# A graph layer on one core: a Silu one turn later behind another ScalarE copy, an epsilon moved from GpSimd to ScalarE, and a sort's small additions moved from VectorE to GpSimd

## The chip, the cores and the metric

The kernel runs on one core of a Trainium2 chip. The metric is the device time of one launch in microseconds (us); lower is better. Times are medians of several runs. The profile is of one execution: its *span* runs from the first to the last instruction that the trace holds.

The core's engines work beside each other, each through its own list of instructions in order: TensorE (PE; its loading of weights is shown apart as PEld), VectorE (DVE), ScalarE (ACT) and GpSimd (POOL). SyncE (SP) issues DMAs. An instruction can wait for a semaphore that an instruction on another engine counts up; all that stands behind it on its engine then waits too.

## The reference

3125 nodes of 256 values, 50000 edges sorted by target `dst`, one weight per edge. In short:

```python
xn  = layernorm(x)
# edges: a message from both ends and the weight, two layers with a layer norm between
msg = silu(concat(xn[src], xn[dst], weight) @ mW1 + mb1)
msg = silu(layer_norm(msg, ln_g, ln_b) @ mW2 + mb2)
agg = segment_sum(msg, src, num_segments=3125)
gnn = xn + silu(concat(xn, agg) @ uW1 + ub1) @ uW2 + ub2
x   = x + gnn + linear_attention(xn)          # 8 heads of 64
x   = x + mixture_of_experts(layernorm(x))    # 8 experts, 2 per node
```

The edges are summed by `src`, while they come sorted by `dst`.

## The kernel before

**Stages.** Up to about 56 us the edges are counted per block of nodes (a block is the 125 nodes with one index modulo 25). Then a *sort stage* brings the edges into an order by block of `src`: 16 groups, each with one turn of one-hot products, chunks of 4 edges, and a scatter of the chunks to DRAM by indirect DMA. Beside it the rows of x are normalized and turned, and the table of `dst` rows is made. From about 165 us the table of `src` rows is made (25 tiles), from about 190 us the attention's keys and values (25 tiles). The sorted list is read back, the mixing matrices are made, and from about 342 us the *edge loop* runs. Behind it come node update, routing, experts and the sum.

**A group of the sort.** DVE writes one-hot tiles in bf16 (`lane_hot_e`, L1585; `place_hot`, L1587; six products `place_val`, L1590). PE multiplies them (L906), ACT copies the result out of PSUM into `pieces` (L1272) and the middle field into `sort_sb` (L1273). DVE function `land` (L1566 to L1577) adds pieces to the two other fields of `sort_sb` (L1569 to L1571), and adds two parts of a chunk number from PSUM, which PE made with 7 small matmuls (L912), to `chunk_to` (L1575, L1577). POOL then scatters the group with 7 indirect DMAs (L729). `land(g - 1)` stands on DVE behind the tiles of group g. SP reads the sorted list back (L572) when all 112 scatters have landed; ACT is its first reader (L1314).

**The edge loop.** 424 tiles of 128 edges are taken two at a time as 212 *units*. In every *turn* n each engine works on several units, each at another step of the way:

- POOL gathers the `dst` rows of later units by indirect DMA into `msg1` (L763), two units at a time (a *pair*, four DMAs).
- PE makes the `src` part with one-hot weights (`pre`, L1069). DVE adds it to the gathered rows (`pre_sb`, L1747). ACT takes the Silu in place (L1360): this is `msg1` of unit n.
- DVE takes sums and squares (`est`, L1742, unit n-1). For each pair POOL adds epsilon (`nw_v`, L748), takes the power -1/2 (`nw_y`, L750), and DVE makes the shift (`nw_b`, L1715).
- ACT normalizes (`msg1n`, L1348, unit n-5). PE turns it (L840, unit n-6). ACT copies the turned rows (`msg1T_hi`, L1341) and DVE takes what the copy left (`msg1T_lo`, L1734).
- PE multiplies by the second layer's weights (L1052 to L1057, unit n-7), ACT takes the Silu (`msg2`, L1355), PE sums over edges of a node (L1079, unit n-8) and DVE adds that to `agg` (L1725, two per turn).

The order within a turn is the order in which `edge_step` is written for each engine. Turns 20 to 199 are a hardware loop with ten turns in its body; those ahead of it and behind it are written out. Before, ACT's turn is: copy of turned rows (n-6), normalize (n-5), second Silu (n-7), first Silu (n). In the trace's rows below, `msg_t` stands for both `msg1` and `msg2`, since numbers of names are left out; the line tells them apart.

## Time and profile before

| what | value |
|---|---|
| time, median of 3 runs | 1443.81 us (1443.05 to 1444.3) |
| profiled execution, time | 1444.18 us |
| profiled execution, span | 1442.4 us |
| PE busy | 1285.0 us, 89% |
| DVE busy | 1158.9 us, 80% |
| ACT busy | 896.9 us, 62% |
| POOL busy | 859.3 us, 60% |

The shares are means over all stages; no engine's share says what bounds a stage. What ends each engine's waits in a stage says it. Between 380 and 1025 us the loop runs without a change in its rhythm, which makes that stretch the one to read.

### The profile page before, as it was taken

How to read it: one execution, taken by the hardware profiler on the slowest of the kernel's cores; microseconds unless marked ns; L12 is line 12 of the kernel's file. 1: busy time of each engine (PE TensorE's matmuls, PEld its weight loads, DVE VectorE, ACT ScalarE, POOL GpSimd, SP SyncE). 2: the span in 40 equal slices, each digit the busy share in tenths (PEclk: the TensorE clock that was granted, in tenths of full speed). 3: DMA queues.
4: the chain of work that ended last, by engine and by line, in shares of the span. 5: the costliest groups of instructions: out<-in, count | busy, mean ns of one | idle time of the engine just before them, and what ended most of it. 6: DMA issues, size and time to landing. Idle time of an engine off the chain costs nothing.

```text
span 1442.4 us, 31995 instructions
## 1 busy us (share of the span) xinstructions
PE 1285.0 (89%) x8639; PEld 1105.7 (77%) x8640; DVE 1158.9 (80%) x2784; ACT 896.9 (62%) x1796; POOL 859.3 (60%) x960
## 2 busy tenths in 40 slices
PE   2678899996999999999999999999998946999990
PEld 1466778886988888888888888888886745888890
DVE  6999778725999999999999999999973788666662
ACT  0867444523777777777777777777763544666660
POOL 2188773034877777777777777777710014777761
PEclk7589999996999999999999999999999968999995
DMA  3911100021333333333333333333560162444448
GB/s 119 192 32 44 33 13 21 1 67 58 97 106 98 95 96 99 92 95 95 99 93 102 98 96 92 97 97 95 87 190 1 43 252 68 76 76 71 75 59 281
DMA packets 69786, 129.87 MB, mean 90 GB/s; under 512 B 22626, under 2 KB 43424, under 8 KB 69095
## 3 DMA queue, kind: packets, MB, share of 16 engines
q0 software_dynamic: 35408, 74.18, 21.3%
q1 hardware_dynamic: 33538, 51.70, 12.1%
q10 hardware_dynamic: 780, 3.24, 0.6%
q8 instruction: 31, 0.51, 0.2%
q14 instruction: 29, 0.24, 0.1%
HBM read 103.71 MB, written 25.22 MB: 89 GB/s over the span
## 4 chain that ended last, share of the span: by engine, by line
PE 33%; DVE 28%; issue 18%; ACT 11%; DVEq 6%; DMA 3%; ACTq 1%; POOLq 0%; SPq 0%
DVE msg_t L1747 8%; ACT msg1T_hi_t L1341 7%; PE ps L840 4%; DVEq L1725 3%; DVE place_val_t L1590 3%; DVE agg_t L1725 2%; PE ps L1180 2%; DVE est L1742 2%; DVE lane_hot_e_t L1585 2%; PE ps L1209 2%; PE ps L1211 2%; PE ps L1210 2%; PE ps L1181 2%; PE ps L1182 2%; PE ps L1110 2%
## 5 line engine op out<-in xcount | busy, mean ns | idle before, releaser
L763 POOL DMA_INDIRECT msg_t<-dst_table,stage_idx x424 | 412.6, 973 | 122.1 <-issue 120.6
L1360 ACT ACTIVATE msg_t<-msg_t 128x512 f32<-128x512 f32 x212 | 134.0, 632 | 186.9 <-DVE msg_t L1747 186.9
L1052 PE MATMUL ps<-w_hi_t,msg1T_hi_t 128*128 128x256 f32 x848 | 239.1, 304 | 0.0
L1348 ACT ACTIVATE msg1n_t<-msg_t,nw_b,nw_y 128x256 f32<-128x256 f32 x424 | 228.9, 589 | 0.0
L1053 PE MATMUL ps<-w_lo_t,msg1T_hi_t 128*128 128x256 f32 x848 | 221.7, 283 | 0.0
L1079 PE MATMUL ps<-msg_t,hot_t 128*125 128x256 f32 x848 | 217.5, 378 | 0.0
L1734 DVE SCALAR_TENSOR_TENSOR msg1T_lo_t<-ps,msg1T_hi_t 128x512 fp32r<-128x512 f32 x212 | 146.7, 692 | 49.4 <-ACT msg1T_hi_t L1341 47.8
L1725 DVE TENSOR_TENSOR agg_t<-agg_t,ps 125x256 f32 x424 | 175.4, 414 | 7.5 <-PE ps L1079 3.4
L1057 PE MATMUL ps<-w_hi_t,msg1T_lo_t 128*128 128x256 f32 x848 | 170.9, 283 | 0.0
L1053 PEld LDWEIGHTS ps<-w_lo_t,msg1T_hi_t 128*128 128x128 f32 x848 | 163.0, 192 | 0.0
L1052 PEld LDWEIGHTS ps<-w_hi_t,msg1T_hi_t 128*128 128x128 f32 x848 | 161.6, 191 | 0.0
L840 PEld LDWEIGHTS ps<-ident,msg1n_t 128*128 128x128 f32 x848 | 90.4, 142 | 84.1 <-ACT msg1n_t L1348 75.2
L1079 PEld LDWEIGHTS ps<-msg_t,hot_t 128*125 128x125 f32 x848 | 144.3, 187 | 13.1 <-ACT msg_t L1355 0.2
L729 POOL DMA_INDIRECT sorted_edges<-sort_sb_t,chunk_to x112 | 129.6, 1157 | 37.3 <-issue 33.8
L1742 DVE BATCH_NORM_STATS2 est<-msg_t 128x6 f32<-128x512 f32 x212 | 148.5, 701 | 2.1 <-ACT msg_t L1360 2.1
L840 PE MATMUL ps<-ident,msg1n_t 128*128 128x128 f32 x848 | 139.9, 288 | 6.5 <-ACT msg1n_t L1348 3.3
L1747 DVE TENSOR_TENSOR msg_t<-ps,msg_t 128x512 f32<-128x512 f32 x212 | 143.1, 675 | 2.3 <-PE ps L1069 2.3
L1057 PEld LDWEIGHTS ps<-w_hi_t,msg1T_lo_t 128*128 128x128 f32 x848 | 131.9, 191 | 0.0
L1355 ACT ACTIVATE msg_t<-ps 128x512 f32<-128x512 f32 x212 | 123.0, 580 | 3.2 <-PE ps L1057 3.2
L1341 ACT ACTIVATE msg1T_hi_t<-ps 128x512 fp32r<-128x512 f32 x212 | 123.0, 580 | 3.2 <-PE ps L840 3.2
L1069 PE MATMUL ps<-src_hi_t,hotT_t 127*128 x424 | 114.3, 290 | 8.4 <-DVE hotT_t L1707 8.4
L831 POOL DMA_INDIRECT total<-slot_z,to_row x56 | 88.5, 1581 | 48.9 <-ACT slot_z L1432 43.8
(373 smaller groups left out, 3052.4 us busy)
## 6 DMA issues: line engine op xcount, KB each, us to landing
near_rows<-row_list SPq DMA_DIRECT2D x42, 320.0 KB, 3.4
w_sb_t<-in_L_ffn_W_dram SPq DMA_DIRECT2D x16, 512.0 KB, 8.5
msg_t<-dst_table,stage_idx POOLq DMA_INDIRECT x424, 2.8
res_t<-in_x_dram SPq DMA_DIRECT2D x1, 3125.0 KB
total<-zero_chunks_t SPq DMA_DIRECT2D x1, 3125.0 KB, 27.0
dst_table<-dst_stage SPq DMA_DIRECT2D x25, 125.0 KB
xm_table<-xm_t POOLq DMA_DIRECT2D x5, 625.0 KB, 7.4
sum_a_t<-total SPq DMA_DIRECT2D x5, 625.0 KB, 10.8
```

The lines of the kernel that those rows point to most:

```text
L763: pool.indirect_dma_start(out=msg1[:, k, j, :], out_offset=None, in_=dst_table, in_offset=bass.IndirectOffsetOnAxis(stage_idx[:, G * k + j ...
L840: return pe.transpose(out_, in_, ident[0:rows, 0:rows])
L1052: pe.matmul(o[j], part(msg1T_hi, j, c), w2_hi[:, c, :], start=(c == 0), stop=False)
L1053: pe.matmul(o[j], part(msg1T_hi, j, c), w2_lo[:, c, :], start=False, stop=False)
L1057: m = pe.matmul(o[j], part(msg1T_lo, j, c), w2_hi[:, c, :], start=False, stop=(c == KD - 1))
L1079: m = pe.matmul(bank(7 * (kl % 2), D, rows=NP, first=j * D), hot[:, kl % 2, j, 0:NP], msg2[:, kl % 2, j, :], start=True, stop=True)
L1341: A(msg1T_hi[:, kl % 2], bank(3 + kl % 2), ACT.Copy, bias=1.0 / ROOT_D).then_inc(msg1T_sb, 1)
L1348: m = A(msg1n[:, (kl + 1) % 2, j, :], msg1[:, kk, j, :], ACT.Identity, bias=nw_b[:, kk, j:j + 1], scale=nw_y[:, kk, j:j + 1])
L1725: dve.tensor_tensor(a, a, bank(7 * ((k + 1) % 2), D, rows=NP, first=j * D), ALU.add).then_inc(sum_sb, 1)
L1734: dve.scalar_tensor_tensor(msg1T_lo[:, k % 2], bank(3 + k % 2), 1.0 / ROOT_D, msg1T_hi[:, k % 2].bitcast(F32), ALU.add, ALU.subtract).then ...
L1742: dve.bn_stats(est_pairs[:, kk, :], msg1[:, kk].rearrange("p j n -> p n j")).then_inc(spread_ok, 1)
L1747: dve.tensor_tensor(v, bank(1 + k % 2), v, ALU.add).then_inc(pre_sb, 1)
```

## The change

1. **First Silu.** On ACT the first Silu is taken in turn n for unit n-1, not n, and stands right behind the copy of turned rows, not at the turn's end.
2. **Epsilon.** The tensor `eps_sum` and POOL's addition go. ACT adds the epsilon: in every second turn, at its end, one Copy of 128x4 with a bias, from `est` to `nw_v`, behind a wait for the second unit's `est` and one for the power of the pair before. POOL's power waits for it (`var_ok`).
3. **Sort.** The three additions of `land` go to POOL (new semaphore `landed`), ahead of three scatters of earlier groups each time; the other scatters, 70 of 112, follow after the last group. The chunk number's two parts are added up in PSUM by PE (14 matmuls of one column for 7 of two), and DVE is left with one addition. ACT's next but one copy into `pieces`, DVE's `src_lo` and SP's rows of bias wait for `landed`.
4. Two semaphores behind the loop become one (`softmax_ok`).

```diff
@@ GpSimd, sort
+            def land(g):
+                in_chunks = lambda t: t.rearrange("p (j c) -> p j c", c=CHUNK)
+                pool.wait_ge(sort_ok, g + 1)
+                st.did(pool.tensor_tensor(part_w[:, g % 2], pieces[:, g % 2, 3], pieces[:, g % 2, 4], ALU.add))
+                st.did(pool.tensor_tensor(sort_sb[:, g, :, :, 0], in_chunks(pieces[:, g % 2, 0]), in_chunks(pieces[:, g % 2, 1]),
+                                          ALU.add))
+                st.join()
+                pool.tensor_tensor(sort_sb[:, g, :, :, 2], in_chunks(part_w[:, g % 2]), in_chunks(pieces[:, g % 2, 5]), ALU.add)\
+                    .then_inc(landed, 1)
...
+            BESIDE = 3
             for g in range(GROUPS):
...
+                land(g)
+                for q in range(BESIDE * g - BESIDE, BESIDE * g):
+                    if q >= 0:
+                        scatter(q // RUNS, q % RUNS)
+            for q in range(BESIDE * GROUPS - BESIDE, GROUPS * RUNS):
+                scatter(q // RUNS, q % RUNS)
@@ VectorE, sort
-            def land(g):
...
+            def chunk_places(g):
                 dve.wait_ge(chunk_ps, g + 1)
...
+                dve.tensor_tensor(chunk_to[:, g], bank(4 + g % 2, RUNS), run_row[:], ALU.add).then_inc(chunk_ok, 1)
@@ GpSimd, edge loop
-                pool.wait_ge(spread_ok, m + 2)
+                pool.wait_ge(var_ok, pair + 1)
                 if not isinstance(free, int) or free > 0:
                     pool.wait_ge(msg1n_sb, free)
-                st.did(pool.tensor_tensor(nw_v[:], est[:, k:k + 2, :, 2], eps_sum[:].rearrange("p (a b) -> p a b", b=G), ALU.add))
-                st.join()
@@ ScalarE, edge loop
                     A(msg1T_hi[:, kl % 2], bank(3 + kl % 2), ACT.Copy, bias=1.0 / ROOT_D).then_inc(msg1T_sb, 1)
+                m_ = n - 1
+                if here(m_, UNITS):
+                    act.wait_ge(pre_sb, m_ + 1)
+                    v = msg1[:, (k - 1) % TURN].rearrange("p j n -> p (j n)")
+                    A(v, v, ACT.Silu).then_inc(msg1_sb, 1)
...
-                if here(n, UNITS):
-                    act.wait_ge(pre_sb, n + 1)
-                    v = msg1[:, k].rearrange("p j n -> p (j n)")
-                    A(v, v, ACT.Silu).then_inc(msg1_sb, 1)
+                m_ = n - 2
+                if k % 2 == 0 and here(m_, UNITS):
+                    slot = (k - 2) % TURN
+                    act.wait_ge(spread_ok, m_ + 2)
+                    after(act, pow_ok, m_ // 2 if isinstance(m_, int) else pairs + (k - 2) // 2)
+                    A(nw_v[:], est[:, slot:slot + 2, :, 2], ACT.Copy, bias=D * EPS).then_inc(var_ok, 1)
```

ACT in the body of the edge loop, before: one turn and the next turn's first instructions (here names keep their numbers: `msg1_t`, `msg2_t`).

```order
L1341 ACTIVATE msg1T_hi_t_133<-ps 128x512 [waits msg2_ps,msg1T_ps]
L1345 REGISTER_ALU
L1348 ACTIVATE msg1n_t_132<-msg1_t_128,nw_b_243,nw_y_242 128x256 [waits msg1T_ps,rstd_ok]
L1348 ACTIVATE msg1n_t_132<-msg1_t_128,nw_b_243,nw_y_242 128x256
L1355 ACTIVATE msg2_t_135<-ps 128x512 [waits sum_ps,msg2_ps]
L1358 REGISTER_ALU
L1360 ACTIVATE msg1_t_128<-msg1_t_128 128x512 [waits pre_sb]
```

ACT at the same place now, a turn that has the epsilon:

```order
L1356 ACTIVATE msg1T_hi_t_133<-ps 128x512 [waits msg2_ps,msg1T_ps]
L1359 REGISTER_ALU
L1361 ACTIVATE msg1_t_128<-msg1_t_128 128x512 [waits pre_sb]
L1368 ACTIVATE msg1n_t_132<-msg1_t_128,nw_b_241,nw_y_240 128x256 [waits msg1T_ps,rstd_ok]
L1368 ACTIVATE msg1n_t_132<-msg1_t_128,nw_b_241,nw_y_240 128x256
L1375 ACTIVATE msg2_t_135<-ps 128x512 [waits sum_ps,msg2_ps]
L1382 ACTIVATE nw_v_242<-est_239 128x4 [waits pow_ok,spread_ok]
```

The first Silu (on `msg1_t`) went from the end of the turn to second place, and `nw_v` stands at the end in its stead.

DVE in the sort stage before, one group from its last products to the next group's one-hot tile:

```order
L1590 TENSOR_TENSOR place_val_t<-place_hot_t,edge_h_t 125x13x56 x5
L1599 TENSOR_TENSOR xnT_lo_t<-ps,xnT_hi_t 128x2x125 [waits xnT_sb] x2
L1569 TENSOR_TENSOR sort_sb_t<-pieces_t 128x28 [waits sort_ok]
L1570 TENSOR_TENSOR part_w_t<-pieces_t 128x28
L1571 TENSOR_TENSOR sort_sb_t<-part_w_t,pieces_t 128x28 [waits dve_step]
L1575 TENSOR_TENSOR run_to<-ps,run_row 128x7 [waits chunk_ps]
L1577 TENSOR_TENSOR chunk_to<-ps,run_to 128x7 [waits dve_step]
L1585 TENSOR_TENSOR lane_hot_e_t<-pair_iota_t,edge_h_t 125x3328 [waits sort_ps]
```

POOL in the sort stage now, one group and the start of the next:

```order
L727 TENSOR_TENSOR part_w_t<-pieces_t 128x28 [waits sort_ok]
L728 TENSOR_TENSOR sort_sb_t<-pieces_t 128x28
L731 TENSOR_TENSOR sort_sb_t<-part_w_t,pieces_t 128x28 [waits pool_step]
L737 DMA sorted_edges<-sort_sb_t,chunk_to 41472x12 [waits chunk_ok,landed] x3
L727 TENSOR_TENSOR part_w_t<-pieces_t 128x28 [waits sort_ok]
```

Of DVE's five small additions one is left, between `xnT_lo` and `lane_hot_e`; three stand on POOL, in front of three scatters where seven stood.

## Rows read from the trace of the kernel before

**Rows 1.** Busy us (and count) of PE, PEld, DVE, ACT, POOL, 380 to 1025 us
```profile
380.00:1025.00 645.00, 641.81 (x4519) 558.94 (x4517) 600.95 (x1413) 485.24 (x942) 493.56 (x604) 1.00 0.33 97
```

**Rows 2.** One line's instructions: count, duration ns min/median/max, first and last start us
```profile
L1747 DVE TENSOR_TENSOR msg_t<-ps,msg_t x212: 666/675/692, 342.4 to 1059.2; 128x512 f32<-128x512 f32 x106
```

**Rows 3.** Groups by line, 380 to 1025 us: busy us, mean ns, idle before
```profile
L1734 DVE SCALAR_TENSOR_TENSOR msg1T_lo_t<-ps,msg1T_hi_t 128x512 fp32r<-128x512 f32 x189 | 130.8, 692 | 42.9 <-ACT msg1T_hi_t L1341 41.6
...
L763 POOL DMA_INDIRECT msg_t<-dst_table,stage_idx x377 | 366.7, 973 | 106.8 <-issue 105.9 <-ACT msg1n_t L1348 0.9
L750 POOL TENSOR_TENSOR nw_y<-nw_v,minus_half 128x4 f32<-128x4 f32 x95 | 100.1, 1054 | 7.7
L748 POOL TENSOR_TENSOR nw_v<-est,eps_sum 128x4 f32<-128x4 f32 x94 | 19.2, 205 | 36.6 <-DVE est L1742 28.4 <-POOL stage_idx L758 7.3
L758 POOL CAST stage_idx<-recs_t 128x8 int32 (+3 forms) x38 | 7.9, 207 | 0.1
...
L1360 ACT ACTIVATE msg_t<-msg_t 128x512 f32<-128x512 f32 x188 | 118.8, 632 | 159.7 <-DVE msg_t L1747 159.7
...
L840 PEld LDWEIGHTS ps<-ident,msg1n_t 128*128 128x128 f32 x756 | 79.2, 140 | 74.7 <-ACT msg1n_t L1348 66.5 <-DVE msg1T_lo_t L1734 8.2
```

**Rows 4.** Timeline of DVE, one turn: start us, us, what [idle before <-releaser]
```profile
706.41 0.68 DVE L1747 TENSOR_TENSOR msg_t<-ps,msg_t 128x512 f32<-128x512 f32 x1
...
708.27 0.69 DVE L1734 SCALAR_TENSOR_TENSOR msg1T_lo_t<-ps,msg1T_hi_t 128x512 fp32r<-128x512 f32 x1 [0.27 <-ACT msg1T_hi_t L1341]
708.88 0.41 DVE L1725 TENSOR_TENSOR agg_t<-agg_t,ps 125x256 f32 x1
709.21 0.70 DVE L1742 BATCH_NORM_STATS2 est<-msg_t 128x6 f32<-128x512 f32 x1
709.83 0.67 DVE L1747 TENSOR_TENSOR msg_t<-ps,msg_t 128x512 f32<-128x512 f32 x1
```

**Rows 5.** Timeline of ACT, the same turn
```profile
707.12 0.63 ACT L1360 ACTIVATE msg_t<-msg_t 128x512 f32<-128x512 f32 x1 [0.83 <-DVE msg_t L1747]
707.66 0.58 ACT L1341 ACTIVATE msg1T_hi_t<-ps 128x512 fp32r<-128x512 f32 x1
708.14 1.08 ACT L1348 ACTIVATE msg1n_t<-msg_t,nw_b,nw_y 128x256 f32<-128x256 f32 x2
```

**Rows 6.** Timeline of PE, one unit turned, one turn earlier
```profile
705.86 0.66 PE L840 MATMUL ps<-ident,msg1n_t 128*128 128x128 f32 x4
```

**Rows 7.** Timeline of ACT, one small instruction of the attention stage
```profile
277.21 0.31 ACT L1307 ACTIVATE kv_ss<-kv_ss,eps_col 125x16 f32<-125x16 f32 x1 [0.80 <-DVE kv_ss L1631]
```

**Rows 8.** Timeline of DVE, one group of the sort stage
```profile
122.04 0.19 DVE L1569 TENSOR_TENSOR sort_sb_t<-pieces_t 128x28 f32<-128x28 f32 x1
...
122.65 0.17 DVE L1577 TENSOR_TENSOR chunk_to<-ps,run_to 128x7 int32<-128x7 f32 x1
122.73 1.88 DVE L1585 TENSOR_TENSOR lane_hot_e_t<-pair_iota_t,edge_h_t 125x3328 bf16<-125x3328 bf16 x1
...
125.10 2.78 DVE L1590 TENSOR_TENSOR place_val_t<-place_hot_t,edge_h_t 125x728 bf16<-125x728 bf16 x6
...
129.13 1.88 DVE L1585 TENSOR_TENSOR lane_hot_e_t<-pair_iota_t,edge_h_t 125x3328 bf16<-125x3328 bf16 x1
```

**Rows 9.** Timeline of PE, the same group's products
```profile
121.53 2.07 PE L906 MATMUL ps<-place_val_t,lane_hot_e_t 125*128 125x168 bf16 x25 [1.30 <-DVE place_val_t L1590]
```

**Rows 10.** Timelines of DVE and POOL, the sort's second group
```profile
63.50 5.48 DVE L1590 TENSOR_TENSOR place_val_t<-place_hot_t,edge_h_t 125x728 bf16<-125x728 bf16 x6
...
64.18 2.53 POOL L722 TENSOR_TENSOR mw_lo_t<-mw_sb,mw_hi_t 128x1024 fp32r<-128x1024 f32 x1 [4.23 <-ACT mw_hi_t L1266]
66.69 1.00 POOL L723 TENSOR_TENSOR bw_cut<-bw,bw_cut 4x256 fp32r<-4x256 f32 x1
```

**Rows 11.** Timelines of POOL and ACT: last scatter, first reader of the sorted list
```profile
233.61 0.98 POOL L729 DMA_INDIRECT sorted_edges<-sort_sb_t,chunk_to  x1 [0.30 <-issue]
...
284.75 0.87 ACT L1314 ACTIVATE side_w_t<-table_in_t 106x512 fp32r<-106x512 f32 x1
```

More of the change, by code:

```diff
@@ L203, in gps_layer @@
         place_hot = sort_use("place_hot_t", [128, GP, PLACES, 2], BF16)
-        part_w = sort_use("part_w_t", [128, PLACES], F32)
+        part_w = at("part_w_t", [128, 2, PLACES], F32, "work", 15872)
         pieces = sort_use("pieces_t", [128, 2, PIECES, PLACES], F32)
@@ L407, in gps_layer @@
             "reached_ok", "sort_in", "sort_ps", "sort_ok", "chunk_ps", "chunk_ok"))
-        scattered, table_ps = sem("scattered"), sem("table_ps")
+        scattered, landed, table_ps = sem("scattered"), sem("landed"), sem("table_ps")
         table_sb, side_out, xnT_lo_ok, w_hi_ok, w_lo_ok = (sem(n) for n in (
@@ L583, in _ @@
             sp.wait_ge(chunk_ok, GROUPS)
-            sp.wait_ge(chunk_ps, GROUPS)
+            sp.wait_ge(landed, GROUPS)
             sp.wait_ge(zeros_out, 16)
@@ L724, in _, with scatter @@
             pool.wait_ge(zeros_out, 16)
-            for g in range(GROUPS):
-                pool.wait_ge(sort_ok, g + 1)
-                pool.wait_ge(chunk_ok, g + 1)
-                for j in range(RUNS):
-                    pool.indirect_dma_start(
-                        out=sorted_edges, out_offset=bass.IndirectOffsetOnAxis(chunk_to[:, g, j:j + 1], 0),
-                        in_=sort_sb[:, g, j].rearrange("p c f -> p (c f)"), in_offset=None).then_inc(scattered, 16)
+            def land(g):
[7 more added lines that the diff above has]
+                    .then_inc(landed, 1)
+            def scatter(g, j):
+                pool.wait_ge(landed, g + 1)
+                pool.wait_ge(chunk_ok, g + 1)
+                pool.indirect_dma_start(
+                    out=sorted_edges, out_offset=bass.IndirectOffsetOnAxis(chunk_to[:, g, j:j + 1], 0),
+                    in_=sort_sb[:, g, j].rearrange("p c f -> p (c f)"), in_offset=None).then_inc(scattered, 16)
+            BESIDE = 3
+            for g in range(GROUPS):
+                land(g)
[4 more added lines that the diff above has]
+                scatter(q // RUNS, q % RUNS)
             pool.wait_ge(table_sb, LOADS)
@@ L771, in edge_pair @@
                     stage(ahead, slot % TURN, i + slot // TURN)
-                roots(m, k, ahead + 2 - TURN)
+                roots(m // 2 if isinstance(m, int) else TURN // 2 * i + k // 2, k, ahead + 2 - TURN)
                 for q in range(2):
@@ L911, in _ @@
                 for j in range(RUNS):
-                    m = pe.matmul(bank(4 + g % 2, 2, first=2 * j), reached[0:NB + 1, g % 2, j * 128:j * 128 + 128],
-                                  group_h[0:NB + 1, g, :], start=True, stop=True)
+                    for h in range(2):
+                        m = pe.matmul(bank(4 + g % 2, 1, first=j), reached[0:NB + 1, g % 2, j * 128:j * 128 + 128],
+                                      group_h[0:NB + 1, g, h:h + 1], start=(h == 0), stop=(h == 1))
                 m.then_inc(chunk_ps, 1)
@@ L1270, in _ @@
                 act.wait_ge(sort_ps, g + 1)
-                after(act, chunk_ok, g - 1)
+                after(act, landed, g - 1)
                 A(pieces[:, g % 2].rearrange("p v t -> p (v t)"), bank(g % 2, PIECES * PLACES), ACT.Copy)
@@ L1416, in _ @@
                 copy_xm(t, t // 4 + 1)
-            act.wait_ge(gap_ok, 1)
-            A(wtmp[0:NP], wtmp[0:NP], ACT.Exp).then_inc(exp_ok, 1)
+            act.wait_ge(softmax_ok, GAP_OK)
+            A(wtmp[0:NP], wtmp[0:NP], ACT.Exp).then_inc(softmax_ok, 1)
             act.wait_ge(w2_in, 16 * NE)
@@ L1601, in _ @@
                 if g:
-                    land(g - 1)
-            land(GROUPS - 1)
+                    chunk_places(g - 1)
+            chunk_places(GROUPS - 1)
             dve.wait_ge(zeros_out, 16)
             dve.wait_ge(total_zero, 16)
+            dve.wait_ge(landed, GROUPS)
             heads = wkvT[:].rearrange("p k (h d) -> p (k h) d", d=HD)
```

27 lines of the change are left out of this document (7 added, 20 removed).

## The prediction, made before the changed kernel was run

> **What bounds the kernel now.** I read the busy times of a stretch first. Between 380 and 1025 us the edge loop fills 645 us, and PE, DVE, POOL and ACT are busy for 642, 601, 494 and 485 of them [rows 1]. PE looks like the bound, but its busy time is modelled, so I went on to what ends the waits. In the groups by line, ACT's first Silu stands 188 times in these 645 us, so a turn takes 3.43 us, and before each ACT idles 0.85 us (159.7 / 188) for DVE's addition; DVE idles 0.23 us (42.9 / 188) for ACT's copy of turned rows; PE idles 0.40 us (74.7 / 188), nearly always for ACT's normalizing [rows 3]. Three engines that all wait for each other are paced by a ring, and the timelines show it. DVE's addition runs from 706.41 to 707.09; ACT's Silu starts at 707.12; the copy behind it ends at 708.24; DVE's `msg1T_lo` starts at 708.27, `agg` at 708.88, `est` at 709.21, and the next addition at 709.83 [rows 4, 5]. The ring is 3.42 us long, which is the turn. No data ties the Silu to the copy, since they belong to different units: only ACT's order does, because the Silu stands ahead of the next turn's copy.
>
> **The first Silu.** Now the copy stands ahead of the Silu, and the Silu works on a unit whose addition DVE ended in the turn before. So the ring is cut. What is late next is asked at each place that could wait:
>
> - `est` still needs the Silu in the same DVE turn. From the copy's start, the Silu may start after 0.48 us (707.66 to 708.14) and ends 0.63 us later, at 1.11; `est` comes up at 0.58 + 0.03 + 0.61 + 0.33 = 1.55 [rows 4, 5]. It doesn't wait, by 0.44 us.
> - Copy, Silu, normalizing, PE's turning and the next copy make a ring of their own: 0.48 + 0.54 + 1.08 + 0.66 and two handovers of about 0.04, 2.84 us [rows 5, 6]. That is less than a turn.
>
> With no ring left as long as 3.42 us, the fullest engine sets the turn. Per turn, without the waits named: PE (645 - 74.7) / 188 = 3.03 us. DVE (645 - 42.9) / 188 = 3.20 us at most; an instruction that need not wait starts 0.08 us before the one ahead ends (708.88 against 708.96, [rows 4]), so 3.12 us at least. ACT (645 - 159.7) / 188 = 2.58 us [rows 3].
>
> **The epsilon.** It leaves POOL: 19.2 us of additions and the 36.6 us of idle time before them, most of it a wait for `est` that only a slower DVE caused. That leaves 589 us, 3.13 us a turn. The 7.7 us of idle time before the power hang on the addition and may go as well (3.09 us); on the other side the power now joins the 38 index casts, at up to 0.43 us each (7.3 us were put down to a cast in the trace, 17 times), which makes 3.22 us [rows 3]. On ACT the trace has no Copy of 128x4; the nearest instruction is one of 125x16 with 0.31 us [rows 7], and nothing excludes that it takes next to nothing. At 0.31 us in every second turn ACT has 2.74 us a turn, still far from the bound. Its wait for `est` makes a ring too: 0.70 + 0.31 + 0.58 + 0.61 + 0.33 and handovers, about 2.65 us, in every second turn. Behind it on ACT stands the next copy of turned rows, for which DVE waits. The power's result is due at DVE's `nw_b` about a turn later, and 0.31 + 1.05 us fit into a turn.
>
> So the new turn lies between POOL's 3.09 to 3.22 and DVE's 3.12 to 3.20 us. I take 3.16, the middle of both, 0.27 less than now. The turns from 380 us to the last addition at 1059.2 us [rows 2] number 679 / 3.43 = 198: **53 us less**. The bounds are 3.09 us (67 less) and, with a new wait on top, 3.30 us (26 less). The first dozen turns and the draining I count at nothing.
>
> **The sort.** DVE is back to back from one `lane_hot_e` at 122.73 to the next at 129.13 us, 6.40 us, and `land` takes 0.69 of them (122.04 to 122.73). One addition stays, 0.17 us long and 0.10 with overlap, so 0.59 us go, 15 times: 9 us at most [rows 8]. But POOL's additions run beside DVE's bf16 products now. How that goes stands in the second group: six products took 5.48 us instead of 2.78, while POOL ran two additions of 2.53 and 1.00 us [rows 8, 10]. DVE lost 2.70 us to 3.53 us of POOL. Three additions of some 0.20 us (POOL's smallest in the loop, [rows 3]) would so cost DVE 0.46 us if all meet products, and nothing if they meet its two instructions that read PSUM. At 0.26 us each and fully paid it would be 0.78 us, 3 us more than before over 15 groups. I take 0.2 us saved each, nearer to the clash, since `sort_ok` comes up when DVE is at its one-hot tiles: **3 us less**, bounds 9 less and 3 more.
>
> The Trainium skill, page "SBUF — State Buffer", section "Who interferes with whom", says that a VectorE instruction with two inputs in SBUF excludes a GpSimd one that reads SBUF, since its second input comes through an interface that both share. The second group agrees in kind (2.70 us lost to 3.53). By full exclusion three additions would cost 0.61 us against the 0.59 saved, and the sum would be 1391 us.
>
> At nothing I cost these. PE's seven more matmuls in a group: 25 take 2.07 us, so seven take at most 0.6 us, and PE idles 1.30 us before each group's products [rows 9]. The 70 scatters left over: at 0.98 + 0.30 us they take 90 us from about 158 us on, to 248 us, where they ended at 234.6; their first reader starts at 284.75 us [rows 11], so more than 30 us cover them. The last `landed`: POOL's three additions take as long as DVE's did, and DVE's next instruction waits for a later product anyway.
>
> **The sum.** The profiled execution took 1444.18 us, 0.4 above the median: 1444 - 53 - 3 = **1388 us**.
>
> **Rivals.**
>
> *A part of the gain is eaten by a new wait.* POOL reaches its upper bound of 3.22 us and also stands a little for ACT's `nw_v`, so that the turn is 3.25 to 3.35 us. For it: four engines then lie within 0.2 us of each other, and a jitter of one holds the others. Against it: their work is regular to a few ns. 198 x 0.13 = 26 us, and the sort 0 to 3: 1416 us, between 1402 and 1430.
>
> *All ends fall well.* DVE's 3.12 us holds and the sort saves all: 61 + 9, 1374 us.
>
> *The wait only moves.* If the Silu is done later than 1.55 us after the copy's start, DVE waits at `est` for what it waited for at `msg1T_lo`, and the turn is 3.43 us again: 1441 to 1444 us. The margin of 0.44 us speaks against it.
>
> *Slower: POOL stands behind ACT's queue.* `nw_v` is ACT's last instruction of a turn, behind the second Silu. POOL's pair is 2 x 3.15 = 6.3 us of work against 6.85 us now, so a wait of its power over 0.55 us in each pair makes the kernel slower. If the power waits out the second Silu (0.58 us) and `nw_v` (0.31 us), 0.89 us, the turn gets 0.17 us longer: 198 x 0.17 = 34 us, 1475 us with the sort's 3. Against it: gathers of the pair before fill POOL until then, and the wait shows only if they end early.
>
> **How the numbers follow.** Forecast (1375 to 1402 us) 0.58, a part eaten 0.24, all ends well 0.08, the wait only moves 0.05, slower 0.05. The range of 1372 to 1420 us leaves out the two last cases, the far half of the second and a little of the third, 0.18 or so. A measurement of this kernel can tell about 0.2% (3 us) from no change: faster 0.90, same 0.05, slower 0.05.
>
> **What the changed profile would show.** In the loop: ACT's Silu with hardly any idle time before it, DVE's `msg1T_lo` without its 0.23 us, and the distance between DVE's additions at 3.12 to 3.22 us. POOL should show gathers and powers with little but the 0.30 us of issue between them. If instead `est` waits for the Silu, the wait has moved; if the power waits for `nw_v` by more than 0.5 us a pair, the slower case is on. In the sort: distance of `lane_hot_e` between 5.8 and 6.6 us, with single products stretched where POOL adds. The forecast is wrong if the loop's turn is over 3.25 us, or if the stages between sort and loop come out longer because the list is read back late.

## The result and the profile after

The changed kernel takes 1395.1 us (median of 8 runs, 1391.7 to 1396.7), the kernel before 1443.5 us in the same comparison: a ratio of 0.966, with a 95% interval from 0.964 to 0.967, or 48 us less. The forecast was 56 us less, 1388 us, with a range of 1372 to 1420 us.

The profiled execution has a span of 1393.5 us, 48.9 less than before. Two stages hold all of that. The first row below, on VectorE's addition in the edge loop, answers to [rows 2]. The last addition comes 675.0 us after the first one (1010.3 - 335.3) instead of 716.8 (1059.2 - 342.4): 41.8 us from the loop. The loop also begins 7.1 us earlier: that comes from the stages ahead of it, the sort above all. What follows the last addition lasts 383.2 us in both.

One line's instructions of the changed kernel: count, ns min/median/max, first and last start:

```profile
L1761 DVE TENSOR_TENSOR msg_t<-ps,msg_t x212: 660/675/692, 335.3 to 1010.3; 128x512 f32<-128x512 f32 x106
```

Mean turns below are (last start - first start) / 211, the filling of the loop included: 3.40 us before, 3.20 us now. In the loop's even part a turn is 0.02 to 0.03 us longer than this mean, 3.43 us before and 3.22 now.

Groups by line of the changed kernel, 380 to 970 us, answering to [rows 3] (busy us, mean ns, idle before):

```profile
L777 POOL DMA_INDIRECT msg_t<-dst_table,stage_idx x367 | 356.4, 971 | 104.8 <-issue 104.5 <-ACT nw_v L1382 0.3
L1756 DVE BATCH_NORM_STATS2 est<-msg_t 128x6 f32<-128x512 f32 x183 | 127.9, 699 | 0.0
L1748 DVE SCALAR_TENSOR_TENSOR msg1T_lo_t<-ps,msg1T_hi_t 128x512 fp32r<-128x512 f32 x183 | 125.5, 686 | 1.8
L1361 ACT ACTIVATE msg_t<-msg_t 128x512 f32<-128x512 f32 x183 | 114.2, 624 | 0.0
L1356 ACT ACTIVATE msg1T_hi_t<-ps 128x512 fp32r<-128x512 f32 x184 | 110.1, 598 | 88.9 <-PE ps L854 87.4
L764 POOL TENSOR_TENSOR nw_y<-nw_v,minus_half 128x4 f32<-128x4 f32 x92 | 102.0, 1109 | 21.1 <-ACT nw_v L1382 13.2 <-POOL stage_idx L772 5.9
```

The old ring is gone: ACT's Silu has lost its 159.7 us of idle time, `msg1T_lo` has 1.8 us left of 42.9, and `est` waits for nothing. What has come in their place is ACT's copy (L1356), which waits 88.9 us for PE's turning of rows. So the engine to look at is PE. POOL isn't full: its powers wait 13.2 us in all for ScalarE's `nw_v`.

Timeline of PE in the changed kernel, a little over one turn (start us, us, what):

```profile
473.01 0.60 PE L854 MATMUL ps<-ident,msg1n_t 128*128 128x128 f32 x4
473.36 0.36 PE L1067 MATMUL ps<-w_hi_t,msg1T_hi_t 128*128 128x256 f32 x1
...
475.36 1.03 PE L1094 MATMUL ps<-msg_t,hot_t 128*125 128x256 f32 x4
476.23 0.60 PE L854 MATMUL ps<-ident,msg1n_t 128*128 128x128 f32 x4
```

A turn is 476.23 - 473.01 = 3.22 us, and no row of it has a bracket with idle time: PE goes from one matmul to the next without a wait. From 400 to 900 us every turn takes 3.22 us, from the first turning matmul to the next turn's. The parts are 0.35 us for the four turning matmuls, 2.00 from L1067 to L1094, and 0.87 for the two matmuls of L1094, which the trace shows as four passes. The forecast took PE's own work for 3.03 us and looked for the bound elsewhere.

In the sort stage, one group of VectorE and the joins on POOL beside it answer to [rows 8]:

```profile
116.36 1.88 DVE L1598 TENSOR_TENSOR lane_hot_e_t<-pair_iota_t,edge_h_t 125x3328 bf16<-125x3328 bf16 x1
...
118.72 2.93 DVE L1603 TENSOR_TENSOR place_val_t<-place_hot_t,edge_h_t 125x728 bf16<-125x728 bf16 x6
...
122.30 1.88 DVE L1598 TENSOR_TENSOR lane_hot_e_t<-pair_iota_t,edge_h_t 125x3328 bf16<-125x3328 bf16 x1
```

```profile
117.25 1.82 POOL L737 DMA_INDIRECT sorted_edges<-sort_sb_t,chunk_to  x1 [0.30 <-issue]
...
119.08 0.27 POOL L727 TENSOR_TENSOR part_w_t<-pieces_t 128x28 f32<-128x28 f32 x1
119.32 0.53 POOL L728 TENSOR_TENSOR sort_sb_t<-pieces_t 128x28 f32<-128x28 f32 x1
119.94 0.42 POOL L731 TENSOR_TENSOR sort_sb_t<-part_w_t,pieces_t 128x28 f32<-128x28 f32 x1
```

A group takes 122.30 - 116.36 = 5.94 us in place of 6.40. The clash is there, and it falls mostly on POOL: the three joins, which have 0.25 us each where VectorE rests (below, at 158.58), take 1.22 us here, while six products take 2.93 us in place of 2.78. VectorE pays 0.15 us a group. The third scatter of a group, which falls beside the one-hot tile, is stretched too: 1.82 us in place of 0.96. So POOL has no free time in a steady group: the joins follow 0.01 us after that scatter.

The end of the sort looks different. Timelines of ScalarE, VectorE, POOL and PE:

```profile
153.68 0.20 ACT L1288 ACTIVATE sort_sb_t<-ps 128x28 f32<-128x28 f32 x1
```

```profile
159.55 1.09 DVE L1623 TENSOR_TENSOR src_lo_t<-ps,src_hi_t 125x256 fp32r<-125x256 f32 x3 [5.48 <-POOL sort_sb_t L731]
```

```profile
155.05 0.98 POOL L737 DMA_INDIRECT sorted_edges<-sort_sb_t,chunk_to  x1 [0.45 <-POOL sort_sb_t L731]
...
158.58 0.25 POOL L727 TENSOR_TENSOR part_w_t<-pieces_t 128x28 f32<-128x28 f32 x1
```

```profile
160.03 0.58 PE L899 MATMUL ps<-mw_hi_t,xnT_hi_t 128*128 128x256 f32 x1 [2.15 <-DVE src_lo_t L1623]
```

The pieces of the last group are ready at about 153.9 us, but POOL still has three scatters of an earlier group ahead of their joins. In this execution VectorE waits 5.48 us for `landed`, and PE 2.15 us behind it.

### The profile page after: what moved, and what is told of

Same layout as the page of the kernel before. It is cut to its first block, busy times and chain, and to the rows that moved or that the text cites. A ratio compares the mean times of both kernels' runs of the same rounds, so it can differ in the third digit from the quotient of the medians.

```text
span 1393.5 us, 32243 instructions
## 1 busy us (share of the span) xinstructions
PE 1245.9 (89%) x8751; PEld 1121.9 (81%) x8752; DVE 1143.6 (82%) x2720; ACT 913.4 (66%) x1902; POOL 858.1 (62%) x901
## 4 chain that ended last, share of the span: by engine, by line
PE 77%; DVE 9%; POOL 4%; DMA 3%; issue 3%; ACT 2%; DVEq 0%; ACTq 0%; POOLq 0%; SPq 0%
PE ps L1094 13%; PE ps L854 10%; PE ps L1072 7%; PE ps L1067 7%; PE ps L1068 7%; PE ps L1084 7%; POOL sorted_edges L737 3%; PE ps L1195 2%; PE ps L1224 2%; PE ps L1226 2%; PE ps L1225 2%; PE ps L1196 2%; PE ps L1197 2%; PE ps L1125 2%; PE ps L1156 1%
## 5 line engine op out<-in xcount | busy, mean ns | idle before, releaser
L1067 PE MATMUL ps<-w_hi_t,msg1T_hi_t 128*128 128x256 f32 x848 | 239.4, 304 | 0.0
L1094 PE MATMUL ps<-msg_t,hot_t 128*125 128x256 f32 x848 | 217.5, 378 | 0.0
L1356 ACT ACTIVATE msg1T_hi_t<-ps 128x512 fp32r<-128x512 f32 x212 | 126.8, 598 | 107.1 <-PE ps L854 105.6
L1739 DVE TENSOR_TENSOR agg_t<-agg_t,ps 125x256 f32 x424 | 174.8, 412 | 17.4 <-issue 12.9
L1067 PEld LDWEIGHTS ps<-w_hi_t,msg1T_hi_t 128*128 128x128 f32 x848 | 162.3, 191 | 0.0
L1094 PEld LDWEIGHTS ps<-msg_t,hot_t 128*125 128x125 f32 x848 | 144.2, 187 | 13.1 <-ACT msg_t L1375 0.2
L737 POOL DMA_INDIRECT sorted_edges<-sort_sb_t,chunk_to x112 | 124.4, 1110 | 34.0 <-issue 29.6
L764 POOL TENSOR_TENSOR nw_y<-nw_v,minus_half 128x4 f32<-128x4 f32 x106 | 117.5, 1109 | 38.1 <-ACT nw_v L1382 29.5
L854 PE MATMUL ps<-ident,msg1n_t 128*128 128x128 f32 x848 | 128.8, 275 | 3.4 <-ACT msg1n_t L1368 3.4
L854 PEld LDWEIGHTS ps<-ident,msg1n_t 128*128 128x128 f32 x848 | 106.5, 142 | 25.7 <-ACT msg1n_t L1368 4.3
```

What stands on the lines that cost most here:

```text
L737: pool.indirect_dma_start(out=sorted_edges, out_offset=bass.IndirectOffsetOnAxis(chunk_to[:, g, j:j + 1], 0), in_=sort_sb[:, g, j].rearran ...
L854: return pe.transpose(out_, in_, ident[0:rows, 0:rows])
L1067: pe.matmul(o[j], part(msg1T_hi, j, c), w2_hi[:, c, :], start=(c == 0), stop=False)
L1094: m = pe.matmul(bank(7 * (kl % 2), D, rows=NP, first=j * D), hot[:, kl % 2, j, 0:NP], msg2[:, kl % 2, j, :], start=True, stop=True)
L1739: dve.tensor_tensor(a, a, bank(7 * ((k + 1) % 2), D, rows=NP, first=j * D), ALU.add).then_inc(sum_sb, 1)
```

## The experiments

Each kernel ran in a comparison with the kernel before; times of different comparisons are set against each other by their ratio to it.

**The Silu alone.** The kernel before with one step moved on ScalarE:

```diff
                     A(msg1T_hi[:, kl % 2], bank(3 + kl % 2), ACT.Copy, bias=1.0 / ROOT_D).then_inc(msg1T_sb, 1)
+                m_ = n - 1
+                if here(m_, UNITS):
+                    act.wait_ge(pre_sb, m_ + 1)
+                    v = msg1[:, (k - 1) % TURN].rearrange("p j n -> p (j n)")
+                    A(v, v, ACT.Silu).then_inc(msg1_sb, 1)
...
-                if here(n, UNITS):
-                    act.wait_ge(pre_sb, n + 1)
-                    v = msg1[:, k].rearrange("p j n -> p (j n)")
-                    A(v, v, ACT.Silu).then_inc(msg1_sb, 1)
```

> The kernel before with the first Silu moved behind the copy, epsilon and sort as before. Theory 1: the ring is cut, and the loop then stands at the next fullest engine. That is not PE, whose own work I now read as 3.22 us a turn, but POOL with the epsilon still on it: (645 - 28.4) / 188 = 3.28 us a turn. 198 turns x 0.15 = 29 us less than before, about 1414 us. Theory 2: PE's 3.22 us alone sets the loop, the epsilon is idle time, and the Silu's move has the whole gain of the loop: about 42 us less, 1402 us. Theory 3: the wait only moved until the epsilon went too: turn 3.42, about 1443 us.

It took 1404.0 us, a ratio of 0.975 (0.972 to 0.978): 36 us less. Its additions and its POOL groups, 380 to 970 us:

```profile
L1748 DVE TENSOR_TENSOR msg_t<-ps,msg_t x212: 660/671/693, 338.2 to 1019.2; 128x512 f32<-128x512 f32 x106
```

```profile
L763 POOL DMA_INDIRECT msg_t<-dst_table,stage_idx x365 | 355.7, 975 | 101.4 <-issue 99.3 <-DVE est L1743 1.8 <-ACT msg1n_t L1353 0.3
L750 POOL TENSOR_TENSOR nw_y<-nw_v,minus_half 128x4 f32<-128x4 f32 x91 | 94.5, 1039 | 7.4
L748 POOL TENSOR_TENSOR nw_v<-est,eps_sum 128x4 f32<-128x4 f32 x91 | 18.7, 206 | 6.6 <-POOL stage_idx L758 2.9 <-ACT msg1n_t L1353 0.9
```

The loop lasts 681.0 us, 35.8 less than before, so the Silu's move has most of the gain. The epsilon's wait for `est` has gone with the ring, from 36.6 us of idle time to 6.6, without the epsilon having moved. POOL hardly waits for another engine any more (1.8 and 0.3 us before gathers, some 1 us before the epsilon), so it is nearly full. But it doesn't set most turns: of the 181 turns of these 590 us, counted by the first turning matmul, 153 take 3.22 us, which is PE's own work as in the changed kernel. The longer ones, up to 3.93 us, come at most twice in ten turns and make the mean 3.25. So theory 2 has the bound of most turns right, and theory 1 the fact that something is left for the epsilon, though with 3.28 us a turn too much. What makes the longer turns isn't shown; with the epsilon moved they are gone.

**The epsilon alone.** The kernel before with the epsilon on ScalarE, at the turn's end behind the Silu (and with the two semaphores behind the loop made one):

```diff
                     A(v, v, ACT.Silu).then_inc(msg1_sb, 1)
+                m_ = n - 2
+                if k % 2 == 0 and here(m_, UNITS):
+                    slot = (k - 2) % TURN
+                    act.wait_ge(spread_ok, m_ + 2)
+                    after(act, pow_ok, m_ // 2 if isinstance(m_, int) else pairs + (k - 2) // 2)
+                    A(nw_v[:], est[:, slot:slot + 2, :, 2], ACT.Copy, bias=D * EPS).then_inc(var_ok, 1)
```

> The kernel before with the epsilon alone moved to ScalarE, as the last instruction of every second turn, behind the first Silu, which stays where it was. Theory 1: the ring of 3.42 us is uncut, and the new instruction of 0.20 us now stands in it between the Silu and the copy of turned rows, in every second turn: some 0.15 / 2 us a turn, up to 15 us more, 1443 to 1459 us. Rival: POOL's relief is a gain of its own, 12 us less (3.28 to 3.22 us a turn), 1431 us.

It took 1453.2 us, a ratio of 1.008 (1.005 to 1.010): about 11 us more. ScalarE's timeline in it:

```profile
705.14 0.63 ACT L1356 ACTIVATE msg_t<-msg_t 128x512 f32<-128x512 f32 x1 [0.83 <-DVE msg_t L1749]
705.68 0.19 ACT L1362 ACTIVATE nw_v<-est 128x4 f32<-128x4 f32 x1
705.78 0.58 ACT L1337 ACTIVATE msg1T_hi_t<-ps 128x512 fp32r<-128x512 f32 x1
```

The small instruction begins 0.10 us before the copy, between the Silu and the copy, in every second turn: 0.05 us a turn, 198 x 0.05 = 10 us. The ring was the bound, and whatever is put into it is paid, while POOL's relief counts for nothing.

**The sort alone.** All parts of the change that concern the sort, and the edge loop as before (the two edits above taken back).

> The kernel before with the sort part alone (pieces joined on GpSimd, chunk places by matmul, scatters three a group, the two waits on landed); the edge loop as before. Theory 1: the parts add up, and this one gives the 7.1 us by which the loop started earlier: 1436 us. Rival: 3 us as forecast, and the rest of the 7 us in the changed kernel came from elsewhere: 1440 us. In its trace a steady group takes 5.93 us instead of 6.40, and VectorE waits some 5 us for the last join on POOL.

It took 1437.9 us against 1441.6, a ratio of 0.9967 (0.9953 to 0.9981): 2.7 to 6.8 us less. The additions of its loop:

```profile
L1758 DVE TENSOR_TENSOR msg_t<-ps,msg_t x212: 660/674/691, 335.8 to 1052.9; 128x512 f32<-128x512 f32 x106
```

The loop is as long as before (717.1 us) and starts 6.6 us earlier than in the profile before. So the sort's edits do nothing to the loop and bring its start forward. But some of those 6.6 us are no gain of the sort edits. In the profile before, VectorE stood still once, beside a PE at half its clock:

```profile
89.38 0.74 DVE L1599 TENSOR_TENSOR xnT_lo_t<-ps,xnT_hi_t 128x250 fp32r<-128x250 f32 x2 [1.92 <-ACT xnT_hi_t L1285]
```

```profile
84.00:88.00 4.00, 4.00 (x22) 3.11 (x20) 3.42 (x8) 1.75 (x5) 3.23 (x3) 0.50 0.05 12
```

The 0.50 is the granted clock, 1.2 GHz, and PE is busy all of the 4 us; in the changed kernel the same stretch has 1.00. With the Silu alone, where the sort's code is unchanged, this stall is missing too and the loop starts at 338.2 us instead of 342.4. The kernel before itself ran, in this comparison, from 1439.6 us at a mean granted clock of 0.947 to 1448.0 us at 0.937. So executions differ by some us that no edit made, and two single traces can't show a difference of that size.

**The last joins first.** The changed kernel with the scatters that stood between the joins of the last two groups put behind them:

```diff
                 for q in range(BESIDE * g - BESIDE, BESIDE * g):
-                    if q >= 0:
+                    if q >= 0 and g < GROUPS - 2:
                         scatter(q // RUNS, q % RUNS)
-            for q in range(BESIDE * GROUPS - BESIDE, GROUPS * RUNS):
+            for q in range(BESIDE * (GROUPS - 3), GROUPS * RUNS):
```

> The changed kernel, but the joins of the last two groups stand ahead of the scatters that were queued between them (the scatters of those groups follow at the end). Theory: the 5.48 us in which VectorE waits at the end of the sort for GpSimd's last join are these scatters, and PE's source table waits 2.15 us behind it: 2 to 5 us less than the changed kernel, 1390 to 1393 us, with the wait at 1 us or less. Rival: something later takes the time up (the loop starts on a transfer or another engine's work), and it stays at 1395 us.

It took 1393.0 us, a ratio of 0.966 (0.964 to 0.968), the same as the changed kernel. VectorE's timeline, and the windows of 160 to 165 us, of the changed kernel and of this one (after the sum come the busy times of PE, PEld, DVE, ACT and POOL, then the granted clock):

```profile
158.30 0.96 DVE L1623 TENSOR_TENSOR src_lo_t<-ps,src_hi_t 125x256 fp32r<-125x256 f32 x2 [2.29 <-ACT src_hi_t L1308]
```

```profile
160.00:165.00 5.00, 4.97 (x28) 4.86 (x29) 4.71 (x8) 1.33 (x4) 3.78 (x5) 0.67 0.20 27
```

```profile
160.00:165.00 5.00, 4.05 (x34) 3.85 (x33) 4.44 (x8) 2.12 (x6) 3.78 (x5) 1.00 0.18 26
```

The wait for POOL is gone, PE has no gap and stays at its full clock. From the last one-hot tile to the loop it takes 187.8 us (148.0 to 335.8) instead of 189.3 (146.0 to 335.3), so 1.5 us come back, as before the change (187.7). But in this execution the sort began 0.6 us later, had a stall of 1.2 us early on and came out 1.9 us later, and over the runs the difference can't be told from nothing.

The wait isn't even there in every kernel with this sort. The next experiments on the loop leave the sort as the changed kernel has it. In the trace of the first of them, one matmul more, POOL is less late:

```profile
157.48 0.96 DVE L1625 TENSOR_TENSOR src_lo_t<-ps,src_hi_t 125x256 fp32r<-125x256 f32 x2 [2.29 <-ACT src_hi_t L1310]
```

VectorE waits 2.29 us, for ScalarE, as with the last joins first. So it does in two more of them (no low parts, PE's order), while it waits 5.5 us in the sort alone and without the weights' low part. The loop starts at 335.3 to 336.0 us in the three traces with the long wait and at 331.4 to 335.8 in the four without. What the wait costs stays open, then; it is 1.5 us only between the two traces set side by side above.

**One matmul more.** In the changed kernel, and by itself in the kernel before:

```diff
+                        if j == 0:
+                            pe.matmul(o[j], part(msg1T_hi, j, 0), w2_lo[:, 0, :], start=False, stop=False)
                         if j == 0:
                             pe.wait_ge(msg1T_lo_sb, m_ + 1)
```

> The changed kernel with one more PE matmul in every turn (the low part of one block of weights is added twice, so that the result is off by it). Theory 1: PE bounds the changed loop with 3.22 us of its own work; the matmul takes 0.12 us, the turn 3.34 us, and the kernel 212 x 0.12 = 25 us more, 1418 us. Theory 2, as forecast: PE has 3.03 us of work and POOL or VectorE sets 3.22 us; the matmul hides in the rest and the time stays at 1393 us.

> The kernel before with the same matmul more in every turn (the low part of one block of weights counted twice). Theory 1: PE's own work was 3.22 us in a ring of 3.42, so 0.12 us more hides: 1442 us, at most 3 us more. Rival: PE's busy time of 642 in 645 us was true and PE bounded the loop before as well: 25 us more, 1467 us.

The changed kernel came to 1419.2 us, a ratio of 0.985 (0.983 to 0.987), 28 us more than without the matmul by the two ratios; the kernel before to 1.002 (0.9996 to 1.004), no change that can be told. The additions of the one and the other:

```profile
L1763 DVE TENSOR_TENSOR msg_t<-ps,msg_t x212: 660/672/692, 331.5 to 1030.2; 128x512 f32<-128x512 f32 x106
```

```profile
L1749 DVE TENSOR_TENSOR msg_t<-ps,msg_t x212: 666/673/692, 346.5 to 1063.5; 128x512 f32<-128x512 f32 x106
```

(1030.2 - 331.5) / 211 = 3.31 us, 0.11 more than in the changed kernel; 717.0 / 211 = 3.40 us, the same as before the change. A matmul of 0.12 us is paid in full after the change and not at all before it. That settles the bound of the changed loop: PE.

**Less work for PE, then for VectorE too.** The changed kernel without the product of the weights' low part:

```diff
                             pe.matmul(o[j], part(msg1T_hi, j, c), w2_hi[:, c, :], start=(c == 0), stop=False)
-                            pe.matmul(o[j], part(msg1T_hi, j, c), w2_lo[:, c, :], start=False, stop=False)
```

> The changed kernel without the product of the weights' low part in the edge loop: four matmuls of 0.12 us less a turn (that part of the result is left out). Theory 1: PE then needs 2.74 us, and the turn falls to what the forecast took for the bound, VectorE's 3.12 to 3.20 or POOL's (359.4 + 105.6 + 102.0 + 7.4) / 184 = 3.12 us: 3.12 to 3.17 us, 10 to 20 us less, 1373 to 1384 us. Theory 2: POOL or VectorE sets 3.22 us already, and the time stays at 1393 us.

It took 1379.1 us, a ratio of 0.957 (0.955 to 0.959), 13 us less than the changed kernel, and its additions run from 336.0 to 996.6 us, 3.13 us a turn. Theory 1 holds: without PE the forecast's floor of about 3.15 us shows. Which engine makes it? The next kernel also leaves out `msg1T_lo` on VectorE and its product on PE:

```diff
-                        if j == 0:
-                            pe.wait_ge(msg1T_lo_sb, m_ + 1)
-                        for c in range(KD):
-                            m = pe.matmul(o[j], part(msg1T_lo, j, c), w2_hi[:, c, :], start=False, stop=(c == KD - 1))
...
-                    dve.scalar_tensor_tensor(msg1T_lo[:, k % 2], bank(3 + k % 2), 1.0 / ROOT_D, msg1T_hi[:, k % 2].bitcast(F32),
-                                             ALU.add, ALU.subtract).then_inc(msg1T_lo_sb, 1)
```

> The changed kernel without either low part in the edge loop: neither the product of the weights' low part nor VectorE's low part of the turned rows and its product (these parts of the result are left out). PE needs some 2.3 us a turn then, VectorE about 3.15 - 0.61 = 2.5, ScalarE 2.7. Theory 1: behind PE, GpSimd's gathers and powers are the floor, 3.12 us a turn by its rows, and VectorE only stood as full beside it: 3.12 to 3.15 us, 1370 to 1379 us, hardly less than without the weights' low part alone. Theory 2: VectorE set the 3.15 us and GpSimd's rows hide waits: the turn falls to 2.8 us or so, 1310 us.

It took 1382.9 us, a ratio of 0.958 (0.954 to 0.961), and its additions run from 335.1 to 1001.5 us, 3.16 us a turn. The windows of 380 to 960 us of this kernel, and POOL's gathers in them:

```profile
380.00:960.00 580.00, 501.99 (x2918) 386.85 (x2917) 481.43 (x1184) 479.63 (x1000) 468.58 (x492) 0.99 0.36 104
```

```profile
L777 POOL DMA_INDIRECT msg_t<-dst_table,stage_idx x364 | 364.0, 1000 | 100.9 <-issue 87.5 <-ACT nw_v L1377 9.1 <-ACT msg1n_t L1363 4.3
```

VectorE's busy time fell to 481 of 580 us, and the loop gained nothing. POOL waits for ScalarE for only some 15 us of the 580; the rest is gathers, powers, casts and the issue between them, 3.11 us a turn. So GpSimd stands as the second bound, some 0.07 us a turn under PE. That is read from its rows, since no kernel here made GpSimd faster. VectorE, which the forecast set beside it, isn't the bound there.

**PE's order.** The two matmuls that sum a unit (L1094) moved to the start of the next turn, with one turning matmul between them:

```diff
-                        m = pe.matmul(bank(7 * (kl % 2), D, rows=NP, first=j * D), hot[:, kl % 2, j, 0:NP], msg2[:, kl % 2, j, :],
+                        m = pe.matmul(bank(7 * (ks % 2), D, rows=NP, first=j * D), hot[:, ks % 2, j, 0:NP], msg2[:, ks % 2, j, :],
                                       start=True, stop=True)
...
+                        c, j = turns.pop(0)
+                        m = turn(bank(3 + kl % 2, 128, first=c * UE + j * 128),
+                                 msg1n[:, kl % 2, j, c * 128:c * 128 + 128], 128)
```

> The changed kernel with PE's order in the edge loop changed: the two matmuls that sum a unit stand at the start of the next turn, and the first of the four turning matmuls stands between them, so that its weights load under a matmul of two passes. Theory 1: PE bounds the loop at 3.22 us, and as a turning matmul takes 0.09 to 0.11 us alone for its weights, 0.03 to 0.1 us a turn go until VectorE's 3.15 us is the bound: 3.15 to 3.19 us, 6 to 14 us less than the changed kernel, 1379 to 1388 us. Rival: the turning now waits for ScalarE's normalizing, which it is due 0.3 us earlier, and nothing is gained: 1393 us or more.

It took 1408.3 us, a ratio of 0.974 (0.972 to 0.977), 13 us more than the changed kernel. PE's timeline in it:

```profile
502.71 0.59 PE L1065 MATMUL ps<-msg_t,hot_t 128*125 128x256 f32 x2
503.14 0.33 PE L855 MATMUL ps<-ident,msg1n_t 128*128 128x128 f32 x1
503.31 0.59 PE L1065 MATMUL ps<-msg_t,hot_t 128*125 128x256 f32 x2
503.75 0.49 PE L855 MATMUL ps<-ident,msg1n_t 128*128 128x128 f32 x3
503.99 0.36 PE L1089 MATMUL ps<-w_hi_t,msg1T_hi_t 128*128 128x256 f32 x1
```

From the first sum to the first matmul of the weights it takes 1.28 us (502.71 to 503.99); in the changed kernel it is 0.87 + 0.35 = 1.22. The single turning matmul holds PE for 0.17 us before the next sum starts, where the four behind each other need 0.09 each. No row shows a wait, so the rival didn't come true either; the theory's price was wrong. That the weights of the next sum load too late behind so short a matmul fits the rows, but wasn't tested apart.

**What POOL's additions cost VectorE.** The changed kernel with one more addition of 168 elements a row, or the same in six of 28, ahead of the joins, and two scatters a group in place of three (each ran once, for its trace):

```diff
+                flat = lambda t: t.rearrange("p v t -> p (v t)")
+                st.did(pool.tensor_tensor(flat(twice[:]), flat(pieces[:, g % 2, 0:PIECES]), flat(pieces[:, g % 2, 0:PIECES]), ALU.add))
...
-            BESIDE = 3
+            BESIDE = 2
```

> The changed kernel with one more GpSimd addition a group ahead of the joins, 128x168 (all six pieces added to themselves into a spare tile that nobody reads), and two scatters a group in place of three, so that GpSimd keeps up. Theory 1 (the cost of GpSimd to VectorE is the time in which data pass): a product beside a joining addition of 128x28 loses 0.05 us, so 168 elements in one instruction cost at most six times that, 0.3 us, and a steady group takes 6.0 to 6.25 us. Theory 2 (a whole instruction is locked out, as the forecast reckoned): the addition's whole duration, 0.4 to 0.7 us, comes on top: 6.3 to 6.6 us.

> As contend_long, but the same 168 elements in six GpSimd additions of 128x28. Theory 1: the same elements, each with 0.05 us as a joining addition has: 0.3 us, a steady group of 6.0 to 6.25 us, as with the one long addition. Theory 2: six whole instructions of 0.26 us each, 1.5 us more: 7.4 us.

VectorE's products with the long addition beside them, and that addition on POOL:

```profile
116.29 3.37 DVE L1606 TENSOR_TENSOR place_val_t<-place_hot_t,edge_h_t 125x728 bf16<-125x728 bf16 x6
```

```profile
118.14 0.63 POOL L729 TENSOR_TENSOR twice_t<-pieces_t 128x168 f32<-128x168 f32 x1
```

VectorE's group with the six short ones:

```profile
119.34 0.74 DVE L1615 TENSOR_TENSOR xnT_lo_t<-ps,xnT_hi_t 128x250 fp32r<-128x250 f32 x2 [0.58 <-ACT xnT_hi_t L1303]
...
120.08 2.29 DVE L1601 TENSOR_TENSOR lane_hot_e_t<-pair_iota_t,edge_h_t 125x3328 bf16<-125x3328 bf16 x1
```

The six short ones on POOL: count, duration ns min/median/max, first and last start:

```profile
L729 POOL TENSOR_TENSOR twice_t<-pieces_t x6: 222/232/1872, 119.6 to 120.6; 128x28 f32<-128x28 f32 x6
```

With the long addition the six products lose 3.37 - 2.78 = 0.59 us, 0.44 more than in the changed kernel. That is nearly the whole of the addition's 0.47 us at the end of the sort, where VectorE runs no products. A group takes 6.37 us, a little over theory 1 and inside theory 2.

The six short ones don't put theory 2's 1.5 us to the test, since only some of them meet an instruction with two inputs from SBUF. Three begin beside `xnT_lo`, which reads PSUM and keeps its 0.74 us; two more, of 0.22 us each, begin in the one-hot tile's first 0.3 us; and the sixth takes 1.87 us and ends 0.08 us after the one-hot tile. The one-hot tile loses 0.41 us (2.29 for 1.88), the rest of the group some 0.14. The group still takes 6.99 us, because POOL, stretched itself (the six additions take 2.82 us), gives its joins late and VectorE then waits 0.58 us for ScalarE, which waits for the joins. So the group's time misses both theories.

Neither a price for each instruction nor one for each element fits all of it. A join beside products costs VectorE 0.05 us, a fifth of its 0.25; the long addition nearly its whole duration. By the nominal count of elements that POOL adds, VectorE loses 1.8 ns an element to the joins (0.15 us for 84), 2.6 to the long addition (0.44 for 168) and 2.1 in the second group (2.70 for 1280, [rows 10]), but 4.9 in the one-hot tile if three of the short ones count there. What is shown is that the joins cost far less than their duration; by what rule isn't.

These two kernels show something more. With two scatters a group the queue of scatters is longer, and the last one starts at 272.39 and 283.51 us. ScalarE's first reader of the list then stands at:

```profile
289.77 0.91 ACT L1332 ACTIVATE side_w_t<-table_in_t 106x512 fp32r<-106x512 f32 x1 [8.29 <-DMA table_in_t<-sorted_edges]
```

```profile
302.00 0.91 ACT L1332 ACTIVATE side_w_t<-table_in_t 106x512 fp32r<-106x512 f32 x1 [10.68 <-DMA table_in_t<-sorted_edges]
```

17.4 and 18.5 us after the last scatter's start, and the loops begin at 345.5 and 355.7 us. In the changed kernel the two rows that answer to [rows 11] are:

```profile
251.93 1.02 POOL L737 DMA_INDIRECT sorted_edges<-sort_sb_t,chunk_to  x1 [0.30 <-issue]
```

```profile
277.67 0.86 ACT L1329 ACTIVATE side_w_t<-table_in_t 106x512 fp32r<-106x512 f32 x1
```

25.7 us apart, of which the list's landing and reading back need 17.4: some 8 us are left before the longer queue would cost time.

## Why the prediction came out as it did, step by step

- **The ring before.** Right. The Silu's move alone takes 35.8 us from the loop, putting 0.10 us into the ring costs 11 us, and a matmul more on PE costs nothing before the change.
- **No new wait at `est`.** Right: 0.0 us of idle time there.
- **PE's 3.03 us.** Wrong, and the step that mattered. The forecast took (645 - 74.7) / 188 from [rows 3]. Those 74.7 us stand at PE's weight loads (PEld). The matmuls have a row of their own in the same trace, for 380 to 1025 us:

```profile
L840 PE MATMUL ps<-ident,msg1n_t 128*128 128x128 f32 x756 | 123.9, 287 | 3.2
```

  A load runs ahead of its matmul, so it waits while PE is still working: of its 0.40 us a turn only 0.2 were free on PE (3.43 - 3.22). PE's own work could be read from starts in the trace of before. From the first weight matmul to the sums it takes 2.00 us there as well:

```profile
706.27 0.37 PE L1052 MATMUL ps<-w_hi_t,msg1T_hi_t 128*128 128x256 f32 x1
...
708.27 1.03 PE L1079 MATMUL ps<-msg_t,hot_t 128*125 128x256 f32 x4
```

  With four passes of 0.22 us for the sums and 0.41 for the turning (705.86 [rows 6] to 706.27) the trace of before gives 3.29 us at most; 3.22 takes the turning's 0.35 from the changed kernel, where nothing makes it wait. Either is far above 3.03.

  The Trainium skill, page "Perfetto Trace Analysis", section "Identifying the Most-Contended Engine", says that matmul busy time doesn't tell how close PE is to its limit, and judges its headroom by the work done against the peak (MFU) and by the busy share of the weight loads. Here it is 559 of 645 us before [rows 1], 87%, which leaves 0.45 us of a turn of 3.43, and only 0.21 were to be had. In the changed kernel, where no room is left, it is 560.05 of 590 us, 95%:

```profile
380.00:970.00 590.00, 590.00 (x4401) 560.05 (x4399) 576.23 (x1376) 486.52 (x1008) 464.29 (x496) 1.00 0.35 103
```

  So the share points the right way and gives the headroom twice as large as it was; the starts give it as it is.
- **The turn of 3.16 us.** Mis-sized: 3.22 us. The floors between which it was taken do lie there (3.13 us as a mean, once PE has less to do), but PE's floor is above them. 0.21 us a turn instead of 0.27 give 41.8 us instead of 53. That the result lies in the range owes as much to its upper bound, which was set for another reason (a new wait), as to the reckoning. It was luck, too, that two errors went against each other: the loop gave 11 us less than forecast, the stages ahead of it 4 us more.
- **The epsilon.** Right that POOL's wait for `est` would go (it went with the Silu alone) and that ScalarE has room: the instruction takes 0.20 us, under the 0.31 allowed. What it is worth is capped by PE: 3.25 us a turn with the Silu alone to 3.22, some 6 us of the loop, and not the way down to 3.15.
- **The sort's 3 us.** The size was off, to the other side. VectorE saves 0.46 us a group and not 0.2, since POOL's additions cost it 0.15 us (0.22 with one matmul more, whose groups take 6.00 us) and not 0.4 to 0.6. The forecast let each addition block for its whole duration. The Trainium skill, page "SBUF — State Buffer", section "Who interferes with whom", has the two engines exclude each other here; read as exclusion for the whole duration, as the forecast read it, that is 0.61 us a group, and the measurement decides for 0.15. The same section says that the order of issue decides who blocks, and the trace agrees in part: joins that begin while a product is under way stretch from 0.25 to 0.53 us, but the products lose 0.05 us each as well. Of the 7.1 us between the two traces, about 6.6 are saved by the groups, 2.0 are the stall at half clock that before had and the changed kernel had not, and about 1.5 went again between the last one-hot tile and the loop. The runs of the sort alone give the sort's edits 2.7 to 6.8 us.
- **"The last `landed` costs nothing".** Wrong in its reason: three scatters stand ahead of the last joins, and VectorE waits 5.48 us for them in the profiled execution. The forecast had compared durations and forgotten the queue on POOL. The price is 1.5 us between two traces and can't be told from nothing over the runs; three of the kernels that keep this sort don't have the long wait.
- **The scatters left over.** They end at 253 us where 248 were reckoned, and they are hidden, but by some 8 us and not by "more than 30": the reading back of the list between scatter and reader, 17 us, was left out.
- **The rivals.** The wait that only moves and the slower case didn't come: POOL waits 13.2 us for `nw_v` in 92 powers, 0.14 us a pair, far from 0.55. A part of the gain was eaten, though not by a new wait as that rival had it, but by PE's own work.
